# A vision layer with routed experts: both stages in one block, with eight expert tiles known early

### What does this kernel compute?

```python
h = patches(x + pos) @ dense_w + dense_b            # (16, 1024, 256)
h = concat([cls_tok, h], axis=1)                    # (16, 1025, 256)
a = layernorm(h)
q, k, v = rope(a @ wq), rope(a @ wk), a @ wv
h = h + ((q @ k.T) * decay_mask) @ v                # retention: no softmax, decay 0.96875 per step
t = layernorm(h)
p = softmax(t @ router.T)                           # 8 experts
rw, re = top_k(p, 2); rw = rw / rw.sum()
o = t
for e in range(8):                                  # combine[n, e] is rw where e is among token n's two, else 0
    o = o + combine[:, e:e+1] * (gelu(t @ w1[e] + b1[e]) @ w2[e] + b2[e])
out = h + o
```

### Which lines change?

The two blocks become one: on each engine the code of the first stage is followed by that of the second without a barrier, and the second stage's buffers are laid over those of the first that are free earliest. With the counts after 28 placements (the class tokens and 27 blocks), VectorE makes a first table in turns 28 to 30, for the first 8 tiles (`FIRST`): only full tiles, taken expert by expert. Their loads start in turn 31. The splitting of the weights is spread over turns 31 to 33 and the time behind them; all low parts are now on VectorE (GpSimd did 5 of 16). The exponentials of the last block's routing move ahead of its residual. The table of the other 64 tiles is made in two parts: `later_places` (expert and start) ahead of the first tile's low part of g, and `later_waits` (the adds that must have landed) in the second stage's first turn. A Gelu on one column is issued early on ScalarE.

```diff
+FIRST = 2 * STEPS
+FIRST_FROM = 28
...
+        @block.vector
+        def _(dve):
+            tables = tokens.vector(dve, experts)
+            experts.vector(dve, *tables)
...
@@ sync, first stage @@
+                if is_last(i, j):
+
+                    sp.wait_ge(h0_mm, 2 * NB)
+                    sp.wait_ge(h0_done, 2 * NB)
+                    sp.wait_ge(first_ready, 2)
+                    for n in range(NJ):
+                        sp.wait_ge(scattered[n], SCATTERS * FIRST_FROM // NJ)
+                    sp.wait_ge(cls_scattered, 32)
+                    for n in range(STEPS):
+                        experts.load(sp, 0, n)
...
@@ tensor, first stage @@
+                if is_last(i, j, -2):
+                    experts.transposes(pe, 0, 0)
...
@@ scalar, first stage @@
-                if lives(i, j, -2):
+                if lives(i, j, -2) and not is_last(i, j, -2):
                     exps(TILES, both(i, j, -3))
+                if is_last(i, j):
+
+                    act.wait_ge(raw_loaded, 16 * 2 * E)
+                    act.wait_ge(q_mm, 2 * NB)
+                    act.wait_ge(rope_mult, 2 * NB)
+                    experts.high_weights(act, range(0, 4))
+                    act.wait_ge(o_mm, 2 * (NB - 1))
+                    experts.high_weights(act, range(4, 6))
...
+                if is_last(i, j, -1):
+                    act.wait_ge(o_mm, 2 * NB)
+                    experts.high_weights(act, range(6, E))
                 if lives(i, j, -1):
                     second_norm(image(i, j, -1), parity(j, -1))
+                if is_last(i, j, -1):
+                    exps(TILES, both(i, j, -2))
+                    experts.high_x(act, 0, 0)
...
@@ vector, first stage @@
-                    router(TILES, both(i, j, -3), j)
+                    router(TILES, both(i, j, -3), j, range(6, 8) if is_last(i, j, -2) else ())
...
+                if is_last(i, j):
+                    experts.low_weights(dve, range(0, 2))
+                if is_last(i, j, -1):
+                    experts.low_weights(dve, range(5, 6))
                 if lives(i, j, 0):
                     masked(i, j)
+                if is_last(i, j):
+                    experts.low_weights(dve, range(2, 5))
...
+                if is_last(i, j, 3):
+                    first_tiles_used()
+                if is_last(i, j, 2):
+                    first_tiles_experts()
+                if is_last(i, j, 1):
+                    first_tiles_records()
             schedule(dve, turn)
...
             dve.wait_ge(placed, NB + 1)
...
+            experts.low_x(dve, 0, 0)
+            experts.low_weights(dve, range(8, 2 * E))
...
@@ second stage: vector, gpsimd @@
+        low_x(dve, 0, 1)
+        take_share(0, 0)
+        later_places()
+        low_g(0, 0)
+        dve.wait_ge(b2_here, 16)
+
+        def turn(i, j):
+            if lives(i, j, -1):
+                add_b2(*at(i, j, -1))
+            if lives(i, j, 2):
+                low_x(dve, *at(i, j, 2))
+            if lives(i, j, 1):
+                low_g(*at(i, j, 1))
+                take_share(*at(i, j, 1))
+            if isinstance(i, int) and i == j == 0:
+                later_waits()
...
+    def gpsimd(pool):
+        for s, count in first_in_out:
+            pool.wait_ge(s, count)
+        for n in range(STEPS):
+            pool.wait_ge(added[n], OPENED)
```

The low part of the weights, and in `later_waits` the first of the 64 tiles (its `stays` is 0: it waits for all adds before it):

```diff
+    def low_weights(dve, parts):
+
+        for n in parts:
             e, m = n // 2, n % 2
             half = m * SIDE + KC * D
...
+            dve.wait_ge(w_hi_done, n + 1)
+            dve.tensor_tensor(every[:, e, half:half + KC * D], raw[:, e, m, :, :].rearrange("p k n -> p (k n)"),
+                              every[:, e, m * SIDE:half].bitcast(F32), ALU.subtract).then_inc(w_lo_done, 1)
...
+                step(dve.memset(stays[:, 0:1], 0.0))
```

More of the change, by code:

```diff
@@ L20 @@
+from collections import namedtuple
 from contextlib import ExitStack
@@ L97, in vit_kernel @@
         arrivals = [(s, SCATTERS * B) for s in scattered] + [(cls_scattered, 32), (pads_stored, PADS)]
[L99 to L103, removed]
@@ L106, in phase1 @@
[L106 to L109, removed]
+        r_stored, cls_stored = [sem(f"r_stored{j}") for j in range(NJ)], sem("cls_stored")
+        first_in_out = [(s, 16 * B) for s in r_stored] + [(cls_stored, 16), (pads_stored, 16 * (NX - MIN_X + 2))]
@@ new lines, in vit_kernel @@
+        raw_loaded, table_ready = sem("raw_loaded"), sem("table_ready")
+        o_mm, placed = sem("o_mm"), sem("placed")
+        tokens = phase1(nc, sem, wait, pair, raw, expert_of, record_of, adds_due, b1_sb, ident_sb, scattered,
+                        cls_scattered, pads_stored, r_stored, cls_stored, raw_loaded, table_ready, o_mm, placed, records,
+                        x_fm, pos_fm, dense_w, dense_b, bias_cols, cls_rows, wq, wk, wv, router_fm, w1, w2, b1_fm, rope, mask,
+                        ident, iota, before, rows, cls_row, pad_row, starts, steps, numbers, adds_before, odd_rows, out)
@@ new lines, in vit_kernel, with _ @@
+        experts = phase2(nc, top, sem, wait, pair, raw, expert_of, record_of, adds_due, share, row_of, b1_sb, ident_sb,
+                         arrivals, first_in_out, table_ready, o_mm, placed, records, ident, b2, out)
+        block = top.enter_context(nc.Block())
+        @block.sync
+        def _(sp):
+            tokens.sync(sp, experts)
+            experts.sync(sp)
+        @block.tensor
+        def _(pe):
+            tokens.tensor(pe, experts)
+            experts.tensor(pe)
+        @block.scalar
@@ new lines, in _, with phase1 @@
+        def _(act):
+            tokens.scalar(act, experts)
+            experts.scalar(act)
+        @block.vector
+        def _(dve):
+            tables = tokens.vector(dve, experts)
+            experts.vector(dve, *tables)
+        @block.gpsimd
+        def _(pool):
+            tokens.gpsimd(pool, experts)
+            experts.gpsimd(pool)
+def phase1(nc, sem, wait, pair, raw, expert_of, record_of, adds_due, b1_sb, ident_sb, scattered, cls_scattered, pads_stored,
+           r_stored, cls_stored, raw_loaded, table_ready, o_mm, placed, records, x_fm, pos_fm, dense_w, dense_b, bias_cols,
+           cls_rows, wq, wk, wv, router_fm, w1, w2, b1_fm, rope, mask, ident, iota, before, rows, cls_row, pad_row, starts,
+           steps, numbers, adds_before, odd_rows, out):
@@ L311, in first_turn, with is_last @@
             return isinstance(i, int) and i == j == 0
+        def is_last(i, j, d=0):
+            return isinstance(i, int) and NJ * i + j + d == NB - 1
         def schedule(eng, turn):
@@ L387, in _ @@
             schedule(sp, turn)
-            sp.wait_ge(table, 2)
+            sp.wait_ge(table, 1)
             for e in range(E):
@@ L394, in _, with tensor @@
                     .then_inc(pads_stored, 16)
[L395 to L401, removed]
+        def tensor(pe, experts):
             def split_product(dst, x, w, x_stationary, low_ready=None):
@@ new lines, in phase1, with phase2, sb, high_weights @@
+        return Tokens(sync, tensor, scalar, vector, gpsimd)
+def phase2(nc, ctx, sem, wait, pair, raw, expert_of, record_of, adds_due, share, row_of, b1_sb, ident_sb, arrivals,
+           first_in_out, table_ready, o_mm, placed, records, ident, b2, out):
+    def sb(name, shape, dt=F32):
+        return ctx.enter_context(nc.sbuf_tensor(name, shape, dt))
+    SIDE = 2 * KC * D
+    x_in = sb("x_in", [P, STEPS, TILES, REC])
+    b2_sb = sb("b2_sb", [P, E, D])
+    every = sb("every", [P, E, 2 * SIDE], F32R)
+    x_hi = sb("x_hi", [P, 2, KC, W], F32R)
+    x_lo = sb("x_lo", [P, 2, KC, W], F32R)
+    w1_sb = sb("w1_sb", [P, 2, SIDE], F32R)
+    y_full = sb("y_full", [P, TILES, D])
+    g_hi = sb("g_hi", [P, 2, KC, W], F32R)
+    g_lo = sb("g_lo", [P, 2, KC, W], F32R)
+    warm = sb("warm", [P, 1])
+    y_sb = raw[:, 0:STEPS, :, :, :].rearrange("p o m k n -> p o (m k) n")
+    apart = sem("apart_p2")
+    b2_here, w_hi_done, w_lo_done = sem("b2_here"), sem("w_hi_done"), sem("w_lo_done")
+    x_loaded = [sem(f"records_in{n}") for n in range(STEPS)]
+    t_mm, x_hi_done, x_lo_done = sem("t_mm"), sem("x_hi_done"), sem("x_lo_done")
+    w1_here, share_here = sem("w1_here"), sem("share_here")
+    h_mm, gelu_done, g_hi_done, g_lo_done = sem("h_mm"), sem("gelu_done"), sem("g_hi_done"), sem("g_lo_done")
+    y_mm, y_full_done, y_done = sem("y_mm"), sem("y_full_done"), sem("y_done")
+    added = [sem(f"added{n}") for n in range(STEPS)]
+    opened = nc.dram_tensor("opened", [STEPS, P], F32, kind="Internal").ap()
+    def high_weights(act, experts):
+        for e in experts:
+            for m in range(2):
+                act.activation(every[:, e, m * SIDE:m * SIDE + KC * D],
+                               raw[:, e, m, :, :].rearrange("p k n -> p (k n)"), ACT.Copy).then_inc(w_hi_done, 1)
+    def low_weights(dve, parts):
+        for n in parts:
@@ L1303, in w_lo @@
             e, m = n // 2, n % 2
             half = m * SIDE + KC * D
```

(224 more changed lines are left out.)

556 lines of the change are left out of this document (200 added, 356 removed).

### Where does the old version spend its time?

One profiled execution on the slowest core, in us unless ns is written; L12 is line 12 of the kernel. 1 busy time (PEld: TensorE's weight loads), 2 busy tenths in 40 slices (PEclk: granted clock), 3 DMA queues, 4 the chain that ended last, 5 costly groups with the idle time before them and its releaser, 6 DMA issues. The chain is left out here.

```text
span 1451.4 us, 28866 instructions
## 1 busy us (share of the span) xinstructions
PE 1291.3 (89%) x8082; PEld 1131.5 (78%) x8083; DVE 1051.9 (72%) x2964; ACT 729.4 (50%) x1400; POOL 974.9 (67%) x822
## 2 busy tenths in 40 slices
PE   5899999999999999999999933999999989998982
PEld 5688888888888888888888833888888878877871
DVE  3688989989898989899898974555555555555551
ACT  1224333242424233342424225888888888887871
POOL 1246666566665666566666663688888888888887
PEclk9899999999999999999999975999999999999996
DMA  4712323131222313131222245788888888888875
GB/s 167 272 44 76 105 68 112 60 114 65 93 86 71 108 67 112 60 119 60 98 81 79 72 159 192 132 148 150 146 147 148 149 147 148 147 146 143 146 111 64
DMA packets 99537, 167.34 MB, mean 115 GB/s; under 512 B 15488, under 2 KB 75696, under 8 KB 99120
## 3 DMA queue, kind: packets, MB, share of 16 engines
q0 software_dynamic: 53952, 73.47, 27.4%
q1 hardware_dynamic: 45552, 93.47, 21.9%
HBM read 67.13 MB, written 99.77 MB: 115 GB/s over the span
## 5 line engine op out<-in xcount | busy, mean ns | idle before, releaser
L1587 POOL DMA_INDIRECT out<-raw,row_of x288 | 443.9, 1541 | 110.2 <-issue 66.4
L1222 POOL DMA_INDIRECT records<-rec,place_of x256 | 269.5, 1053 | 114.6 <-issue 69.9
L1410 PE MATMUL pair<-every,g_hi 128*128 x1152 | 225.1, 287 | 41.8 <-DVE y_full L1538 41.2
L718 ACT ACTIVATE kt_sb<-pair,key_scale 128x256 f32<-128x256 f32 x128 | 50.1, 474 | 394.6 <-PE pair L498 394.6
L1410 PEld LDWEIGHTS pair<-every,g_hi 128*128 128x128 f32 x1152 | 182.9, 190 | 69.6 <-issue 69.5
L1391 PE MATMUL pair<-x_hi,w_sb 128*128 128x512 f32 x576 | 199.3, 407 | 0.0
L1529 DVE TENSOR_TENSOR g_lo<-pair,g_hi 128x512 fp32r<-128x512 f32 x144 | 92.7, 685 | 128.7 <-ACT g_hi L1462 128.7
L1410 PE MATMUL pair<-every,g_lo 128*128 x576 | 163.1, 283 | 0.0
L1471 ACT ACTIVATE raw<-y_full,share 128x256 f32<-128x256 f32 x288 | 123.0, 497 | 47.5 <-DVE y_full L1538 47.2
L531 PE MATMUL pair<-z_sb,q_sb 128*128 128x264 f32 x512 | 134.8, 386 | 0.0
L1538 DVE TENSOR_TENSOR y_full<-pair,b_sb 128x512 f32<-128x512 f32 x144 | 92.8, 686 | 57.9 <-issue 52.8
(11 more groups left out here) (196 smaller groups left out, 3150.3 us busy)
## 6 DMA issues: line engine op xcount, KB each, us to landing
x_in<-records SPq DMA_DIRECT2D x72, 544.0 KB, 4.6
x_sb<-x_fm SPq DMA_DIRECT2D x32, 512.0 KB, 3.9
out<-r_sb SPq DMA_DIRECT2D x32, 512.0 KB, 3.5
records<-pad SPq DMA_DIRECT2D x15, 544.0 KB, 4.7
out<-raw,row_of POOLq DMA_INDIRECT x288
records<-rec,place_of POOLq DMA_INDIRECT x258, 2.5
raw<-w SPq DMA_DIRECT2D x16, 256.0 KB, 5.1
rope_sb<-rope SPq DMA_DIRECT2D x1, 2048.0 KB, 8.3
```

The costliest lines, as they stand in the source:

```text
L1222: pool.indirect_dma_start(records, bass.IndirectOffsetOnAxis(ap=place_of[:, j, n, c:c + 1], axis=0), rec[:, j, c, :], None).then_inc(scatt ...
L1410: mm = pe.matmul(dst, x[:, o, k, c * P:(c + 1) * P], w, start=(n == 0), stop=(n == 3 * KC - 1))
L1587: pool.indirect_dma_start(out, bass.IndirectOffsetOnAxis(ap=row_of[:, j, c:c + 1], axis=0), y_sb[:, j, c, :], None, compute_op=ALU.add).th ...
```

### How long did it take before?

| | us |
|---|---|
| time, median of 3 runs (1453.31 to 1453.52) | 1453.39 |
| time of the profiled execution | 1453.22 |
| its span | 1451.4 |
| busy: TensorE | 1291.3 (89%) |
| busy: VectorE | 1051.9 (72%) |
| busy: GpSimd | 974.9 (67%) |
| busy: ScalarE | 729.4 (50%) |

### What was expected?

The prediction took GpSimd's train of adds to bound the second stage: 1453.4 us before, less 21 for an earlier first add, plus 4 for two waits, gave 1436 us, range 1429 to 1444.

### Did it help?

The kernel now needs 0.56% less time.

The changed kernel takes 1445.12 us, the median of six runs (1441.23 to 1447.07), against 1452.92 us for six runs of the kernel before: a ratio of 0.9944, 95% interval 0.9934 to 0.9955. Its profiled execution took 1445.21 us, with a span of 1443.4 us.

A forecast was written before the change was run, and what follows sets the result against it.

The forecast's parts named there:

- What bounds the second stage: Second stage: GpSimd, not TensorE, sets the time; 288 adds of 1541 ns one behind the other, 537 us for 72 tiles.
- the second half of the table: Ahead of the first bias add: some 5.3 us of the remaining table would stand there and so delay the first add.
- The moment of the first add: Start of GpSimd's adds: about 21 us earlier, near 893 us instead of 914.13.
- The first expert matmul: Hand-over to the second stage: would start near 871.5 us instead of 897.70, 26 us earlier.
- The failed step: GpSimd's adds, from the first to the end: some 537 us as before, plus 4 us for waits at two tiles.
- The two waits for all adds to land: Tiles 6 and 8, where another expert's run starts: GpSimd waits until the adds land, 2 us each, 4 in all.
- The way to the other side: Every change of expert waits, some ten of 2 us, and last turns 5 us longer: about 1457 us; slower had chance 0.03.
- half of the weights into idle time of the last turns: First stage's last turns: this work, with the first eight tiles' table and first load, would delay the routing some 2 us.

### Why was the prediction right in its mechanism and wrong in its size?

The forecast was 1436 us, 17 us less than before; measured were 1445.1 us, 8 us less. The change is faster because the first expert tiles are loaded while the last block is still being routed and scattered: the first add into the output comes at 895.17 us instead of 914.13. With those loads alone put back behind the last scatter, and all else of the change kept, the first add came 52.5 us after the routing (the moment at which the last block's places are known), as before (52.6); with the early loads it is 31.8. Of the 27.0 us by which the first expert matmul came nearer to the routing, 21.3 hang on those loads. The kernel with the late loads took 1464.9 us, more than before, since from its first add to its end it needs 548.3 us, as the changed kernel does, and not 537.

- **What bounds the second stage: right.** The forecast took the time as the moment of the first add plus GpSimd's train of 288 adds, one behind the other. Two runs show that the end follows them. At two tiles the changed kernel holds the adds back until all before have landed; with these two waits taken out (6.0 us in the trace) the end came 5.9 us nearer to the routing, and the kernel took 1436.9 us. With the second half of the table, 5.4 us of VectorE ahead of the first bias add, cut in four parts in the first four turns, the first add came 6.4 us earlier. With the pauses that went and grew, the train's sum gives 6.3 us at the end, and 6.3 were measured; that kernel keeps its waits and took 1436.1 us. TensorE, 90% busy, held the train up at one tile only.
- **The moment of the first add: nearly right.** Forecast 21 us earlier, measured 19.0. The routing was forecast 2 us later and came 1.9 us later. That closeness is in part luck: the routing lies at 861.53 and 860.53 us in two traces of the kernel before, and between 858.54 and 863.39 in the changed kernel and its variants. Counted from the routing, the first add was forecast 23 us nearer and came 20.8 nearer. The first expert matmul was forecast 26 us earlier and came 25.1. From there to the first add 5.3 us more were forecast, for the second half of the table; it took 5.4. In all it was 6.1 us more: the bias add came 6.8 us later behind that matmul, and ScalarE, which stood idle, began its weighing 0.79 us after it instead of 1.47.
- **The failed step: the train was carried over at its old length of 537 us, with 4 us added.** It took 548.2 us, 11 us more. The two waits for all adds to land, forecast at 2 us each from the 2.5 us that a scatter takes to land, cost 3.14 and 3.51 us instead of 0.30: 6.05 in all. Tile 1 came late, with a pause of 1.64 us instead of 0.30, 1.3 more, not forecast: TensorE stood still for 4.8 us behind the same piece of table, did tile 1's second product at a granted clock of 0.50 in 5.3 us instead of the 2.9 at 1.00, and ScalarE weighed the result only after that. By these two times the product lost 2.4 us to the clock, more than the 1.3; this is an estimate, and no run tried the clock apart from the pause. And each add took 1554 ns instead of 1541: the group's busy time rose from 443.9 to 447.5 us, 3.6 us, not forecast either.
- **The sum closes.** -18.96 + 6.05 + 1.34 + 3.6 = -7.97 us, and the spans differ by 8.0 (1443.4 against 1451.4). The forecast was 9 us too low: 2 of them are the first add, 2 the two waits, 1.3 tile 1 and 3.6 the longer adds.
- **The way to the other side did not come.** For about 1457 us it had some ten changes of expert wait for landed adds, and the last turns 5 us longer. Only two tiles waited; at the other changes of expert no pause on GpSimd was longer than about 0.3 us.
- **A part that gained nothing measurable.** The forecast put half of the weights into idle time of the last turns and let them delay the routing by some 2 us. With all weights back behind the last turn the kernel took 1444.9 us, the same: the first add came 3.6 us later behind the routing, and the routing some 2 us earlier, as far as these traces can tell (one interval to the routing differs by 3.0 us between two traces of the kernel before).

Why one add takes 13 ns longer stays open. It is a property of the program: two traces of the kernel before showed 1541 and 1542 ns, the changed kernel and four variants of it 1554 or 1555. Moving the buffer with the row numbers to its new place, in the kernel before, left them at 1542.

### What carries over to other kernels?

Where one engine issues a train of small transfers back to back, price a change by the moment the train starts and by every pause that it puts into the train, and read each row of the first tiles for what stands ahead of that start: cutting up 5.4 us of table work there brought the end 6.3 us nearer. A wait for a transfer to land should be priced from a row in which such a transfer was waited for, not from the landing time of another kind; where no such row exists, as here before the change, the price is open and the range should say so. And work that is spread into "idle" gaps of a stage that TensorE and VectorE nearly fill is not free; count what it delays there against what it saves later.

### What did the runs show of the hardware?

A full wait in the train of adds, from the end of the last add's row to the start of the next, took 3.14 and 3.51 us in the changed kernel, and 4.95 and 3.14 us with the table in parts; in the two other variants that keep it, it took 3.05 to 3.48 us. The other pauses are about 0.3 us, but for that at tile 1. With the full waits left out the pauses at tiles 6 and 8 were 0.3 us too. So the end of an add's row on GpSimd isn't its landing. The Trainium skill, "Perfetto Trace Analysis", section "DMA Instruction — SWDGE (GPSIMD)", says that the profiler's end of such an instruction is the last descriptor's writing and not the end of the data movement. The trace agrees: the next add, which had to wait for the landing, began 3.05 us or more after that end.

TensorE paused while the table stood ahead of the first bias add, and its clock fell. In the windows of the changed kernel (window, its length, PE busy, then the granted clock, the DMA share and GB/s) it did nothing from 888.5 to 893.2 us; the product of tile 1 behind that ran at a granted clock of 0.50 and took 5.3 us; the same product of tile 2, at 1.00, took 2.9 us (1.0 is 2.4 GHz, 0.5 is 1.2 GHz, its two levels):

```profile
888.50:893.20 4.70, 0.00 (x0) 0.89 0.21 85
893.20:898.60 5.40, 5.31 (x25) 0.50 0.20 24
...
902.40:905.30 2.90, 2.90 (x26) 1.00 0.49 63
```

With the table in parts TensorE did not pause there and kept the full clock:

```profile
880.00:885.00 5.00, 5.00 (x34) 1.00 0.53 177
885.00:890.00 5.00, 5.00 (x36) 1.00 0.31 31
890.00:900.00 10.00, 10.00 (x71) 1.00 0.91 180
```

And one add of this kind took 13 ns, 0.8%, longer in the changed program and its four variants (1554 or 1555 ns in five traces) than in the kernel before and a variant of it (1541 or 1542 ns in three); with 288 in a row that is 3.7 us. Its cause stays open.
